# A local-attention block in which VectorE takes the statistics ahead of its clearing work, and sums M in two halves

## The chip, the cores and the metric

The kernel runs on 8 cores of one Trainium2 chip. Each core takes two of the sixteen sequences of 512 tokens and computes them alone; no core talks to another. The time is that of the slowest core, in device microseconds (us). Engines are named PE (TensorE, matrix multiply), DVE (VectorE), ACT (ScalarE), POOL (GpSimd) and SP (SyncE).

## What is computed

Six residual steps on x (16 x 512 x 128, float32). Only the fifth, the local attention, and the norm ahead of it concern the change:

```python
x = x + 0.5 * _L0_ffn_ref(_layernorm(x), ...)      # gated experts
x = x + _L0_attn_ref(_layernorm(x), ...)           # latent attention
x = x + 0.5 * _L0_ffn_ref(_layernorm(x), ...)
x = x + 0.5 * _L1_ffn_ref(_layernorm(x), ...)      # nearest prototypes
x = x + _L1_attn_ref(_layernorm(x), ...)           # local attention
x = x + 0.5 * _L1_ffn_ref(_layernorm(x), ...)

# _L1_attn_ref: 16 heads of 64, a first token, then windows of 16 tokens
qkv = xp @ w_qkv
kw, vw = 80 keys around each window, and the first token's key and value ahead of them
attn = stable_softmax(where(mask, mask_value, qw . kw))
attn = einsum('gh,bhnij->bgnij', w_th, attn)       # heads mixed
out = einsum('bhnij,bhnjd->bhnid', attn, vw)
out = concatenate([v of the first token, out]) @ w_out + b_out
```

The kernel folds the value weights, the mixing of heads and the output weights into one matrix per head, `M1` (128 x 16 heads x 128). The first token's value enters all heads alike, since each row of probabilities sums to one; its share of the output is that token times `M_sum`, the sum of `M1` over the heads.

## The kernel before

The program has two blocks with a barrier of all engines between them (line 2177). The first holds the latent attention and the feed-forward steps beside it, the second (`Local`) the local attention of both sequences, with the experts and prototypes that are left over beside it. Within a block each engine runs its own instruction list in the order in which the Python code writes it, and waits on semaphores for the others. `program` closes the first block with the prototype step of sequence 0, whose last instruction is DVE's addition to x (L531). Nothing of the second block starts before the barrier, since its buffers lie where those of the first lay.

At the start of the second block the engines do this:

- DVE (`Local.vector`, from L1798) clears five margins: all of `xnT` (1088 values a partition), the key margin of `qk` (512), `x_first` (256), `x_const` (2) and `zT` (16). Each memset counts the semaphore `cleared` up by one. It then sums M over the 16 heads in one reduction (L1804, 2048 values a partition) and counts `summed`. Only then does it take the norm of sequence 0: `vector_stats` (four bn_stats and six small operations; the last, L144, gives the variance), a wait for POOL, and `vector_apply` (L168, four operations).
- POOL (`Norm.pool_rstd`, L157) raises the variance to the power -1/2 between these two, and after the norm adds the output bias to x (`add_bias`, L1734).
- PE (`turn_norm`, L177) transposes the normed tokens, four matmuls against the identity. It waits for all five memsets ahead of that (L2018).
- ACT (`copy_norm`, L182) waits for all five memsets (L1853), copies the transposed tokens from PSUM into `xnT`, and copies one column of them into `x_const` and `x_first`.
- DVE (`windows`, L1762) writes the keys relative to the first token, `kwin`, in two operations.
- PE (`project`, L1932 and L1936) makes nine projections of the first half of the tokens, c = 0 to 7 from `xnT` and from `kwin`, and one of transposes. They go round four PSUM banks, and ACT (even ones) and DVE (odd ones) copy them out (L1691). The first two statistics of the experts' norm of the other sequence (`moe_bn`, L119) stand on DVE between `windows` and its first copy.

`M_sum` is read first by `project_out` (L2010), more than 50 us later. `x_const`, `x_first` and `zT` are read there too, and the margin of `qk` by the first scores.

Of the kernel before, what the change touches and what calls it, by code (L numbers as in the profile page):

```python
# [14 lines left out]
ALU = mybir.AluOpType  # L15
ACT = mybir.ActivationFunctionType
AX = mybir.AxisListType
# [3 lines left out]
NB, L, D = 16 // CORES, 512, 128  # L21
# [9 lines left out]
QW = 32  # L31
# [1522 lines left out]
class Local:  # L1554
# [199 lines left out]
    def vector(self, dve, side):  # L1754
        nc, m, norm = self.nc, self.m, self.norm

        def windows(b):

            dve.wait_ge(norm.out.sem, norm.out.at(b))
            xnT, kwin = self.xnT[:, b], self.kwin[:, b]  # L1760
            for i in (1, 0):
                nc.vector.tensor_scalar(kwin[:, :, i * QW:(i + 1) * QW], xnT[:, i * QW:i * QW + L].rearrange("p (w k) -> p w k", k=QW),  # L1762
                                               xnT[:, QW - 1:QW], None, ALU.subtract).then_inc(self.keys.sem, 1)
# [25 lines left out]
        def add(outs):  # L1789
            for job in outs:  # L1790
# [4 lines left out]
                xk = m.x[:, b * NT + k, :]  # L1795
                nc.vector.tensor_tensor(xk, xk, self.bank(job)[:, 0:D], ALU.add).then_inc(self.added.sem, 1)

        nc.vector.memset(self.xnT[:, :, :], 0.0).then_inc(self.cleared.sem, 1)  # L1798
        nc.vector.memset(self.qk[:, :, :, 1, 0:QW], 0.0).then_inc(self.cleared.sem, 1)
        nc.vector.memset(self.x_first[:, :, :], 0.0).then_inc(self.cleared.sem, 1)  # L1800
        nc.vector.memset(self.x_const[:, :, 0:1], 0.0).then_inc(self.cleared.sem, 1)
        nc.vector.memset(self.zT[:, :, 0:1], 0.0).then_inc(self.cleared.sem, 1)
        dve.wait_ge(*m.m1_ready)
        nc.vector.tensor_reduce(self.M_sum[:, :], m.M1[:, :, :].rearrange("p h o -> p o h"), AX.X, ALU.add).then_inc(self.summed.sem, 1)  # L1804
        dve.wait_ge(m.proto.done.sem, m.proto.done.at(0))
        norm.vector_stats(dve, 0, 0)
        norm.vector_apply(dve, 0, 0)
        windows(0)
        for n in range(NC + 1):
            if n % 2:  # L1810
                project(0, n)
            side.tick()
# [31 lines left out]
    def scalar(self, act, side):  # L1844
        nc, norm = self.nc, self.norm

        def project(b, n):
            act.wait_ge(self.proj.sem, self.proj.at(b, n + 1))
            self.copy_projection(nc.scalar.copy, b, n).then_inc(self.projected[False].sem, 1)

        def copy_norm(b):
            if b == 0:
                act.wait_ge(self.cleared.sem, 5)  # L1853
            norm.scalar(act, b, self.bank(("norm", b, 0)), self.xnT_of(b))
            act.wait_ge(norm.out.sem, norm.out.at(b))
            nc.scalar.copy(self.x_const[:, b, 1:1 + P], self.xnT[:, b, QW - 1:QW].broadcast_to([P, P]))
            nc.scalar.copy(self.x_first[:, b, 0:1], self.xnT[:, b, QW - 1:QW]).then_inc(self.first.sem, 1)

        def exponents(u):
            if u < self.UNITS:  # L1860
                v = u // 2
                if v >= self.PBUFS and u % 2 == 0:

                    act.wait_ge(self.turned.sem, self.turned.at(v - self.PBUFS))
                act.wait_ge(self.mx.sem, self.mx.at(u))
                for g in range(NG):
                    last = nc.scalar.activation(self.p[:, v % self.PBUFS, g, u % 2 * KW:(u % 2 + 1) * KW], self.scored(u)[:, g, :], ACT.Exp,  # L1867
                                                bias=self.nmax[:, u % 4, g:g + 1], accum_out=self.rsum[:, u % 4, g:g + 1])
                last.then_inc(self.exp.sem, 1)

        def copy_back(v):
            if 0 <= v < self.PAIRS and not self.by_dve(("turn", v, 0)):
                self.wait_for_back(act, v)
                self.copy_back(nc.scalar.copy, v).then_inc(self.back[False].sem, 1)

        def copy_z(u):
            if 0 <= u < self.UNITS and not self.by_dve(("attend", u, 0)):
                self.wait_for_z(act, u)
                self.copy_z(nc.scalar.copy, u).then_inc(self.z_sb[False].sem, 1)

        copy_norm(0)
        for n in range(NC + 1):
            if n % 2 == 0:
                project(0, n)
            side.tick()
        for s in range(self.STEPS):
            self.side_steps(side, s)
            for slot in range(self.SLOTS):
                for i in range(2):
                    if slot == self.ACT_EXP[i]:  # L1890
                        exponents(2 * s + i)
                if slot == self.ACT_BACK:
                    copy_back(s - 1)
                for i in range(2):
                    if slot == self.ACT_Z[i]:
                        copy_z(2 * (s - 1) + i)
                if (s, slot) == self.NORM_COPY:
                    copy_norm(1)
                for _, b, n in self.projections(self.ACT_PROJECT, s, slot):
                    if n % 2 == 0:  # L1900
                        project(b, n)
                side.tick()
        side.finish()
        side.start(self.m.after_local[1], 1)
        side.finish()

    def tensor(self, pe, side):
        nc, m, norm = self.nc, self.m, self.norm
# [10 lines left out]
        def turn_norm(b):  # L1919
            bank = take(("norm", b, 0))  # L1920
            keep_warm(nc, m, bank, self.WARM[b])
            norm.tensor(pe, b, bank)
# [77 lines left out]
        def project_out(jobs):  # L2000
            for job in jobs:
                _, b, k = job
                bank = take(job)
                u = b * NW + (k + 1) * self.WB - 1
                for dve in (True, False):
                    if self.copies("attend", dve, u):
                        pe.wait_ge(self.z_sb[dve].sem, self.copies("attend", dve, u))
                if k == 0:
                    pe.wait_ge(self.first.sem, self.first.at(b))
                    pe.wait_ge(self.summed.sem, 1)  # L2010
                    nc.tensor.matmul(bank[:, 0:D], self.x_first[:, b, :], m.M_first[:, :], start=True, stop=False)
                at = min(k, 1)
                nc.tensor.matmul(bank[:, 0:D], self.x_const[:, b, at:at + P], self.M_sum[:, :], start=(k > 0), stop=False)
                for h in range(H):
                    last = nc.tensor.matmul(bank[:, 0:D], self.zT[:, h, k * P:(k + 1) * P], m.M1[:, h, :], start=False, stop=(h == H - 1))  # L2015
                last.then_inc(self.o.sem, 1)

        pe.wait_ge(self.cleared.sem, 5)  # L2018
        turn_norm(0)
        for n in range(NC + 1):  # L2020
            project(("proj", 0, n))
            side.tick()
# [217 lines left out]
```

## Time and profile before

| | us |
|---|---|
| median of 2 runs | 475.56 (473.38 to 477.74) |
| profiled execution, its own time | 475.18 |
| its slowest core, span in the trace | 473.6 |
| spans of the eight cores | 468.0 to 473.6 |

| engine | busy us | share of the span |
|---|---|---|
| PE | 387.7 | 82% |
| PE weight load | 290.1 | 61% |
| ACT | 245.8 | 52% |
| DVE | 230.5 | 49% |
| POOL | 161.7 | 34% |

The profile is of one execution, on its slowest core, core 5. Between the last instruction of the trace and the execution's own time lie 475.18 - 473.6 = 1.6 us. PE is the busiest engine, but over the whole span its share says nothing about the 15 us in which the change sits: there PE stands still for most of the time.

### The profile page before, as it was taken

What the parts mean: (1) busy time and instruction counts of PE and PEld (TensorE: products, weight loads), DVE (VectorE), ACT (ScalarE), POOL (GpSimd) and SP (SyncE); (2) the same over time, 40 slices, a digit from 0 to 9 for tenths busy, and PEclk for the clock granted to TensorE, in tenths of its full rate; (3) what the DMA queues carried; (4) which work ended last, traced back from release to release, by engine and by line L of the source; (5) the groups of instructions that cost most, each with busy time, mean ns of one, the idle gap of its engine ahead of it and who ended that gap; (6) DMA issues with size and microseconds to landing.
All of it is one profiled execution on the core that took longest, in us unless ns stands there. A gap on an engine that the chain in (4) does not pass through costs nothing. (4 is left out here: it accounts for less than half of the span.)

```text
span 473.6 us, 11452 instructions; the slowest of 8 cores (468.0 to 473.6 us)
## 1 busy us (share of the span) xinstructions
PE 387.7 (82%) x3719; PEld 290.1 (61%) x3719; DVE 230.5 (49%) x650; ACT 245.8 (52%) x884; POOL 161.7 (34%) x228
## 2 busy tenths in 40 slices
PE   4995569979979987997777089959889998889795
PEld 3972256647757765655565076536667787767664
DVE  2215446565655467765662654536254344443341
ACT  1233546876857686885821135644266547663112
POOL 5114004875645375577630101432031212310010
PEclk9799666998988999998999589968999999889979
DMA  6920012212253452110000000000000000000000
GB/s 176 184 83 3 0 35 56 66 25 63 56 144 98 123 167 72 51 39 3 1 1 1 0 1 2 3 1 1 1 3 2 1 1 4 1 3 1 24 0 24
DMA packets 20521, 18.02 MB, mean 38 GB/s; under 512 B 7536, under 2 KB 15536, under 8 KB 20208
## 3 DMA queue, kind: packets, MB, share of 16 engines
q1 hardware_dynamic: 17584, 13.10, 11.1%
q10 hardware_dynamic: 2880, 4.19, 2.8%
q8 instruction: 32, 0.52, 0.5%
q14 instruction: 25, 0.20, 0.1%
HBM read 7.32 MB, written 2.62 MB: 21 GB/s over the span
## 5 line engine op out<-in xcount | busy, mean ns | idle before, releaser
L1412 POOL TENSOR_TENSOR latent_p<-latent_p,latent_rinv 128x512 f32<-128x512 f32 (+1 forms) x96 | 83.6, 899 | 76.5 <-DVE latent_rinv L1280 76.4
L1355 ACT ACTIVATE latent_p<-bank,latent_nmax 128x128 f32<-128x128 f32 (+3 forms) x128 | 67.3, 538 | 23.3 <-DVE latent_nmax L1275 22.1
L1275 DVE TENSOR_REDUCE latent_nmax<-bank 128x1 f32<-128x384 f32 (+3 forms) x88 | 55.5, 637 | 36.4 <-PE bank L1489 36.2
L1487 PE MATMUL bank<-latent_stack,q_stack 128*128 128x128 f32 (+3 forms) x128 | 51.4, 449 | 8.5 <-DVE lat L1259 6.1
L1499 PE MATMUL bank<-ident,latent_p 128*128 128x128 f32 x320 | 46.2, 285 | 9.6 <-POOL latent_p L1412 4.0
L1867 ACT ACTIVATE local_p<-bank,local_nmax 128x65 f32<-128x65 f32 x128 | 38.9, 325 | 21.7 <-DVE local_nmax L1772 21.7
L1729 POOL TENSOR_TENSOR local_p<-local_p,local_rinv 128x256 f32<-128x256 f32 x32 | 19.7, 617 | 85.5 <-DVE local_rinv L1777 85.5
L1499 PEld LDWEIGHTS bank<-ident,latent_p 128*128 128x128 f32 x320 | 37.0, 148 | 15.2 <-issue 15.0
L1363 ACT COPY latent_pT<-bank 128x512 f32<-128x512 f32 x56 | 32.1, 591 | 17.3 <-PE bank L1499 16.8
L1487 PEld LDWEIGHTS bank<-latent_stack,q_stack 128*128 128x128 f32 x128 | 26.4, 209 | 17.8 <-issue 17.6
L363 PE MATMUL bank<-expert_w,moe_xnT 128*128 128x512 f32 x64 | 34.5, 628 | 1.9 <-DVE x_res L228 1.3
L1512 PE MATMUL bank<-latent_pT,lat 128*32 128x128 f32 x640 | 26.0, 293 | 5.5 <-ACT latent_pT L1363 3.7
L1489 PE MATMUL bank<-causal,identb 128*128 128x128 bf16 x128 | 29.9, 241 | 0.0
L2015 PE MATMUL bank<-M,local_zT 128*128 128x128 f32 x256 | 29.9, 275 | 0.0
L228 DVE SCALAR_TENSOR_TENSOR x_res<-bank,moe_w,x_res 128x128 f32<-128x128 f32 x64 | 22.2, 347 | 15.2 <-PE bank L363 10.7
L2015 PEld LDWEIGHTS bank<-M,local_zT 128*128 128x128 f32 x256 | 29.2, 192 | 0.0
L50 PE MATMUL bank<-ident 128*128 128x128 f32 x164 | 24.9, 308 | 4.6 <-POOL ident L750 2.8
L1867 ACT ACTIVATION_READ_ACCUMULATOR local_p<-bank,local_nmax 128x1 f32 x128 | 27.5, 215 | 0.0
L50 PEld LDWEIGHTS bank<-ident 128*128 128x128 f32 x164 | 23.2, 220 | 6.5 <-issue 6.3
L1355 ACT ACTIVATION_READ_ACCUMULATOR latent_p<-bank,latent_nmax 128x1 f32 x128 | 27.0, 211 | 0.0
L1998 PE MATMUL bank<-local_pT,xwin 64*128 64x512 f32 (+1 forms) x64 | 20.6, 552 | 7.7 <-ACT local_pT L1702 7.7
L305 ACT ACTIVATE moe_part<-bank,moe_w 128x128 f32<-128x128 f32 x64 | 19.0, 373 | 13.5 <-PE bank L363 12.8
(233 smaller groups left out, 752.1 us busy)
## 6 DMA issues: line engine op xcount, KB each, us to landing
q_stack<-q_high SPq DMA_DIRECT2D x56, 64.0 KB, 2.0
q_stack<-q_low SPq DMA_DIRECT2D x56, 64.0 KB, 2.0
Wqk<-in_L_attn_w_qkv SPq DMA_DIRECT2D x2, 512.0 KB
products_per_g<-fold_buf ACTq DMA_DIRECT2D x1, 1024.0 KB, 6.1
rows_per_h<-products_per_g ACTq DMA_DIRECT2D x1, 1024.0 KB, 5.1
products_per_h<-fold_buf ACTq DMA_DIRECT2D x1, 1024.0 KB, 3.9
x_res<-in_L_attn_x_bld SPq DMA_DIRECT2D x2, 256.0 KB, 3.5
expert_w<-in_L_ffn_expert_w SPq DMA_DIRECT2D x1, 512.0 KB, 7.8
```

The costliest lines, as they stand in the source:

```text
L50: nc.tensor.matmul(bank[:, 0:P], m.ident[:, :], m.ident[:, :], start=True, stop=True)
L363: nc.tensor.matmul(m.side[half], self.xnT[:, k * P:(k + 1) * P], m.expert_w[:, half * L:(half + 1) * L], start=True, stop=True).then_inc(s ...
L1275: nc.vector.tensor_reduce(self.nmax[:, u % 2, j0:j1], self.scored(u, beat), AX.X, ALU.max, negate=True).then_inc(self.mx.sem, 1)
L1355: nc.scalar.activation(self.p[:, u % self.PBUFS, j, 0:n], self.scored(u, beat)[:, j - j0, :], ACT.Exp, bias=self.nmax[:, u % 2, j:j + 1], ...
L1363: nc.scalar.copy(self.pT[:, u % 2, k, :], self.bank(job)).then_inc(self.back[False].sem, 1)
L1412: last = nc.gpsimd.tensor_tensor(pu, pu, bc(self.rinv[:, u % 4, j:j + 2], 2, end - start), ALU.mult)
L1487: nc.tensor.matmul(bank[:, j - j0, :], self.qS[:, (b * NG + g) % 2, j, qb * P:(qb + 1) * P], self.latS[:, b, 0:(qb + 1) * P], start=True, ...
L1489: last = nc.tensor.matmul(bank[:, j - j0, qb * P:(qb + 1) * P], m.identb[:, :], m.causal[:, :], start=False, stop=True, skip_group_check=True)
L1499: last = nc.tensor.transpose(bank[:, j * P:(j + 1) * P], self.p[:, u % self.PBUFS, j, k * P:(k + 1) * P], m.ident[:, :])
L1512: last = nc.tensor.matmul(bank[j * LD:(j + 1) * LD, 0:P], self.lat[:, b, k, :], self.pT[:, u % 2, k, j * P:(j + 1) * P], start=(k == 0), s ...
L1867: last = nc.scalar.activation(self.p[:, v % self.PBUFS, g, u % 2 * KW:(u % 2 + 1) * KW], self.scored(u)[:, g, :], ACT.Exp, bias=self.nmax[ ...
L2015: last = nc.tensor.matmul(bank[:, 0:D], self.zT[:, h, k * P:(k + 1) * P], m.M1[:, h, :], start=False, stop=(h == H - 1))
```

## The change

DVE's order at the start of the second block is rewritten. The wait for x and `vector_stats` come first, then the memset of `xnT`, then `vector_apply`, the other four memsets, the first half of the sum of M (64 of 128 columns), `windows`, and the second half. Three waits change with it: ACT needs only the first memset for its copy into `xnT` and all five for the copies behind it; PE waits for the memsets behind `turn_norm` and not ahead of it; and `project_out` waits for both halves of the sum.

```diff
+        def sum_M(half):
+            at = slice(half * D // 2, (half + 1) * D // 2)
+            nc.vector.tensor_reduce(self.M_sum[:, at], m.M1[:, :, at].rearrange("p h o -> p o h"), AX.X, ALU.add).then_inc(self.summed.sem, 1)
+
+        dve.wait_ge(m.proto.done.sem, m.proto.done.at(0))
+        norm.vector_stats(dve, 0, 0)
         nc.vector.memset(self.xnT[:, :, :], 0.0).then_inc(self.cleared.sem, 1)
-        nc.vector.memset(self.qk[:, :, :, 1, 0:QW], 0.0).then_inc(self.cleared.sem, 1)
+        norm.vector_apply(dve, 0, 0)
         nc.vector.memset(self.x_first[:, :, :], 0.0).then_inc(self.cleared.sem, 1)
         nc.vector.memset(self.x_const[:, :, 0:1], 0.0).then_inc(self.cleared.sem, 1)
         nc.vector.memset(self.zT[:, :, 0:1], 0.0).then_inc(self.cleared.sem, 1)
+        nc.vector.memset(self.qk[:, :, :, 1, 0:QW], 0.0).then_inc(self.cleared.sem, 1)
         dve.wait_ge(*m.m1_ready)
-        nc.vector.tensor_reduce(self.M_sum[:, :], m.M1[:, :, :].rearrange("p h o -> p o h"), AX.X, ALU.add).then_inc(self.summed.sem, 1)
-        dve.wait_ge(m.proto.done.sem, m.proto.done.at(0))
-        norm.vector_stats(dve, 0, 0)
-        norm.vector_apply(dve, 0, 0)
+        sum_M(0)
         windows(0)
+        sum_M(1)
...
             if b == 0:
-                act.wait_ge(self.cleared.sem, 5)
+                act.wait_ge(self.cleared.sem, 1)
             norm.scalar(act, b, self.bank(("norm", b, 0)), self.xnT_of(b))
             act.wait_ge(norm.out.sem, norm.out.at(b))
+            act.wait_ge(self.cleared.sem, 5)
...
-                    pe.wait_ge(self.summed.sem, 1)
+                    pe.wait_ge(self.summed.sem, 2)
...
+        turn_norm(0)
         pe.wait_ge(self.cleared.sem, 5)
-        turn_norm(0)
```

How the instructions of DVE stand at the start of the second block, a - for before and a + for after (the branches are the block's entry):

```order
-L1798 MEMSET local_xnT 128x1088
-L1799 MEMSET local_qk 128x16x32
-L1800 MEMSET local_x_first 128x256
-L1801 MEMSET local_x_const 128x2
-L1802 MEMSET local_zT 128x16
-L1804 TENSOR_REDUCE local_M_sum<-M 128x128
+L2146 UNCONDITIONAL_BRANCH
+L2200 UNCONDITIONAL_BRANCH
 L119 BN_STATS local_bn<-x_res 128x6 x4
```

Six instructions no longer stand between the block's entry and the statistics. Where they went, on the same engine, from the end of the statistics (L144) to the first projection's copy (L1691):

```order
 L144 SCALAR_TENSOR_TENSOR local_var_eps<-local_sums 128x4
+L1804 MEMSET local_xnT 128x1088
 L168 TENSOR_SCALAR local_xn<-x_res,local_mean,local_rstd 128x128 x4
+L1806 MEMSET local_x_first 128x256
+L1807 MEMSET local_x_const 128x2
+L1808 MEMSET local_zT 128x16
+L1809 MEMSET local_qk 128x16x32
+L1800 TENSOR_REDUCE local_M_sum<-M 128x64
 L1762 TENSOR_SCALAR kwin<-local_xnT 128x16x32 x2
+L1800 TENSOR_REDUCE local_M_sum<-M 128x64
 L119 BN_STATS moe_bn<-x_res 128x6 x2
 L1691 COPY local_qk<-bank 128x2x256
```

The xnT memset lies between the variance and `vector_apply`, four memsets and half a sum between `vector_apply` and `windows`, the other half behind `windows`. On ACT, at the copy of the norm, the waits stand so:

```order
 L182 COPY local_xnT<-bank 128x512 [waits local_margins_cleared,local_xn_transposed]
-L1856 COPY local_x_const<-local_xnT 128x128 [waits local_xnT]
-L1857 COPY local_x_first<-local_xnT 128x1
+L1862 COPY local_x_const<-local_xnT 128x128 [waits local_xnT,local_margins_cleared]
+L1863 COPY local_x_first<-local_xnT 128x1
 L1691 COPY local_qk<-bank 128x2x256 [waits local_projections] x4
```

The order on ACT is the same; one wait has moved in part behind the first copy.

## Rows read from the trace of the kernel before

**Rows 1.** Cores: span, and mean granted clock of TensorE.

```profile
core 0: 468.0 us, clock 0.927
...
core 2: 470.8 us, clock 0.916
...
core 5: 473.6 us, clock 0.910
```

**Rows 2.** Timeline of DVE (start us, duration, line, tile, idle before).

```profile
259.76 0.96 DVE L1798 MEMSET local_xnT<- 128x1088 f32 x1 [1.16 <-DVEq L2177]
260.78 0.48 DVE L1799 MEMSET local_qk<- 128x512 f32 x1
...
261.49 3.56 DVE L1804 TENSOR_REDUCE local_M_sum<-M 128x128 f32<-128x2048 f32 x1
...
264.96 0.86 DVE L119 BATCH_NORM_STATS2 local_bn<-x_res 128x6 f32<-128x128 f32 x4
...
266.69 0.16 DVE L144 SCALAR_TENSOR_TENSOR local_var_eps<-local_sums 128x4 f32<-128x4 f32 x1
...
272.54 0.89 DVE L1762 TENSOR_SCALAR kwin<-local_xnT 128x512 f32<-128x512 f32 x2 [3.31 <-ACT local_xnT L182]
273.34 0.48 DVE L119 BATCH_NORM_STATS2 moe_bn<-x_res 128x6 f32<-128x128 f32 x2
276.43 0.69 DVE L1691 COPY local_qk<-bank 128x512 f32<-128x512 f32 x1 [2.62 <-PE bank L1936]
```

**Rows 3.** Chain of work that ended last (start us, length, what).

```profile
267.00 1.01 POOL local_rstd L157
...
268.12 1.13 DVE local_xn L168 x4
...
269.38 1.10 PE bank L177 x4
...
270.55 1.28 ACT L182
271.85 0.59 ACT local_xnT L182
...
272.58 1.19 PE bank L1932 x2
273.77 0.85 PE bank L1936 x2
...
279.35 0.43 PE bank L1936 x2
```

**Rows 4.** Timeline of PE, the last matmuls ahead of the barrier.

```profile
254.96 2.84 PE L607 MATMUL bank<-AT,proto_hwT 128*128 128x128 f32 x24
```

**Rows 5.** Core 5 by half-microseconds; behind POOL comes PE's granted clock.

```profile
262.50:263.00 0.50, 0.00 (x0) 0.00 (x0) 0.50 (x1) 0.00 (x0) 0.00 (x0) 0.56 0.00 0
...
276.00:276.50 0.50, 0.50 (x3) 0.38 (x3) 0.07 (x1) 0.00 (x0) 0.00 (x0) 0.79 0.00 0
```

**Rows 6.** The same view of core 5, two later stretches.

```profile
316.00:322.00 6.00, 6.00 (x83) 4.30 (x80) 1.50 (x5) 2.67 (x14) 1.50 (x2) 0.50 0.01 3
448.00:454.00 6.00, 4.21 (x16) 3.39 (x17) 0.67 (x3) 2.57 (x13) 0.00 (x0) 0.69 0.01 1
```

**Rows 7.** The same stretches of core 0.

```profile
316.00:322.00 6.00, 6.00 (x96) 4.34 (x93) 2.27 (x8) 3.20 (x18) 1.63 (x2) 0.88 0.01 3
448.00:454.00 6.00, 6.00 (x32) 4.09 (x33) 2.85 (x10) 0.82 (x4) 2.11 (x2) 1.00 0.00 0
```

**Rows 8.** Timeline of DVE, norm and windows of sequence 1.

```profile
346.16 1.26 DVE L168 TENSOR_SCALAR local_xn<-x_res,local_mean,local_rstd 128x128 f32<-128x128 f32 x4 [0.87 <-POOL local_rstd L157]
...
349.17 1.01 DVE L1762 TENSOR_SCALAR kwin<-local_xnT 128x512 f32<-128x512 f32 x2 [0.75 <-ACT local_xnT L182]
```

**Rows 9.** Timeline of POOL in that stretch.

```profile
345.96 0.61 POOL L1729 TENSOR_TENSOR local_p<-local_p,local_rinv 128x256 f32<-128x256 f32 x1
...
348.23 1.27 POOL L1734 TENSOR_TENSOR x_res<-x_res,b_out 128x512 f32<-128x512 f32 x1
```

## The prediction

> **What bounds the kernel at this place.** I read the cores view first. The slowest core needs 473.6 us [rows 1], and the execution's own time is 475.18, so 1.58 us lie outside the span. Over the whole span PE is the busiest engine, but the change sits right behind the barrier, so the timelines from 257 us on are what counts. There the reader should see one engine at a time at work. PE's last 24 matmuls ahead of the barrier end at 254.96 + 2.84 = 257.80 [rows 4], and its next work in the chain is the norm's transposes at 269.38 [rows 3], 11.6 us later. In that gap DVE starts its first memset at 259.76 and its statistics only at 264.96 [rows 2]. The chain of waits then goes straight through: DVE's statistics, POOL's rstd at 267.00, DVE's `vector_apply` at 268.12, PE's transposes, ACT's table load at 270.55 and copy at 271.85, PE's first projection at 272.58 [rows 3]. Each link is released by the one before. So in this stage the limit is a chain of single operations, and whatever stands ahead of the statistics on DVE is paid in full.
>
> Nothing else ends later here. Behind the barrier no engine has other work: the side work (`moe`) starts on DVE only behind `windows`, and no load is on its way that the block waits for. A shift at the block's start should therefore move all that follows.
>
> **What is taken out of the chain.** Five memsets and the sum of M stand ahead of the statistics: from 259.76 to 264.96 [rows 2], that is 5.20 us. In the new order none of them does. The statistics begin where the first memset began, except for their wait on the prototype step's x. DVE itself added to x before the barrier, so the wait is long satisfied; between two dependent small operations on DVE such a wait shows as about a tenth of a microsecond at most, and I take 0.1 for it. Gain so far 5.1 us.
>
> **What is put into the waits, one by one** (times of core 5, all with the statistics at 259.76).
>
> - *The xnT memset behind the variance.* The variance (L144) starts 266.69 - 264.96 = 1.73 us after the statistics do, and `vector_apply` 268.12 - 264.96 = 3.16 us after [rows 2, 3]; so at 261.49 and 262.92. The memset takes 260.78 - 259.76 = 1.02 us with its gap [rows 2]. Started at 261.6, it ends at 262.6, 0.3 us before POOL's result is there. Cost nothing, hidden under POOL's 1.01 us. Without that cover it would be 1.0 us.
> - *Four memsets behind `vector_apply`.* They take 261.49 - 260.78 = 0.71 us [rows 2], and start at 262.92 + 1.13 = 264.05. They end at 264.8.
> - *First half of the sum.* No row shows a reduction of this form at half size. The whole took 264.96 - 261.49 = 3.47 us [rows 2] for 2048 values; the half is at least zero and at most the whole. I take 1.74, since a memset of 1088 values against one of 512 (0.96 against 0.48) says that the time goes with the count. It ends at 266.5. `windows` can start at 272.54 - 5.20 = 267.3, so 0.8 us are left. If the half took all of 3.47, it would end at 268.2, 0.9 late. But PE first runs a projection from `xnT` alone and reads `kwin` only at 273.77 [rows 3], 0.8 us after the first of the two `windows` operations is through (272.54 + 0.45); so at that bound only some 0.1 us would be lost.
> - *Second half, behind `windows`.* DVE is free of `windows` at 273.34, works 0.48 us on the experts' statistics and then waits 2.62 us for PE before its first copy [rows 2]. 1.74 us fit into it and leave 0.9. At the upper bound of 3.47 the copy would be 0.85 late, and with the 0.9 of the first half under 1.8. This copy frees a bank that PE asks for only four projections later, and the pairs of matmuls in between take 0.85 or 0.43 us each, so I set at most 0.5 us for it. Queued behind the second half on DVE are the experts' statistics; their next reader comes several copies later.
> - *The moved waits.* PE's wait for the five memsets now stands behind the transposes, and ACT's behind the first copy. All five are done at 264.8. The transposes run from 269.38 - 5.20 = 264.2 and ACT's copy ends at 267.2, so both waits are open before they are reached. Had the memsets not been ready, PE's first projection would be next in line. Cost nothing. ACT's table load (1.28 us [rows 3]) stays where it was, released by PE's transposes, since the copy it belongs to still waits for them.
> - *POOL's bias addition* now runs beside memsets and half a sum. In sequence 1 two DVE operations beside POOL took 1.26 against 1.13 us and 1.01 against 0.89 [rows 2, 3, 8, 9], 0.12 or 0.13 more each. The 0.8 us left ahead of `windows` hold that.
>
> Sum: 5.20 - 0.10 = **5.1 us** less, from 475.18 to **470.1 us**. The profiled run lies 0.4 below the median of 475.56 of the two runs; by that median it would be 470.5.
>
> **PE's clock.** On core 5 the granted clock fell from full (2.4 GHz) to half (1.2 GHz): 0.56 on average from 262.5 to 263.0 puts the fall at 262.56 [rows 5], 4.8 us after PE's last matmul. The transposes would now come at 264.2, after 6.4 us of rest instead of 11.6, still 1.6 us behind the fall. So I don't expect the clock to be kept, and the transposes stay at 1.10 us. The rise is at 276.2 [rows 5], 3.6 us behind the first projection. Until then a pair of projection matmuls takes 0.85 us, afterwards 0.43 [rows 3]. Whether the rise comes at the same distance I can't read; each microsecond that it comes earlier or later is worth half a microsecond. I take no change and give it 0.9 to either side.
>
> **A rule against the sum.** For POOL's rstd beside a long DVE memset no row exists; the nearest are those of sequence 1, where the DVE operation overlapped POOL's by 0.41 and 0.33 us and lost 0.13 and 0.12 [rows 3, 8, 9]. If POOL in its turn were held until the memset ends at 262.6, rstd would start 0.8 late (261.8 to 262.6) and the chain with it: 470.9 us. The Trainium skill ("SBUF — State Buffer", the section "SBUF: two separate sides") says that the pair of ports that DVE and GpSimd share is locked by whichever instruction starts first, for its whole length, and the other fully blocks. By that the two operations of sequence 1 would have lost 0.41 and 0.33 us; the rows show a third of it. The rule covers only DVE instructions that need both ports or have two SBUF inputs, and no run here shows whether a memset is one.
>
> **The rivals.**
>
> 1. *As summed:* 470.1 us, with its own range of 469.0 to 471.3 for the clock's 0.9 and the small terms. Chance 0.60.
> 2. *POOL held by the memset:* 0.8 of the gain is lost, 470.9. For it speaks that the two now run together for the first time; against it the mild loss in sequence 1. Chance 0.08.
> 3. *No late clock dips on the slowest core.* Core 5 ran at 0.50 from 316 to 322 us and at 0.69 from 448 to 454, where core 0 had 0.88 and 1.00 [rows 6, 7]. Core 5 ends 5.6 us behind core 0 and 2.8 behind core 2 [rows 1]. Where such dips fall depends on where the clock's changes meet PE's pauses, and a shift of 5 us moves that. If no core has both, the slowest is like core 2: 470.8 + 1.6 - 5.1 = 467.3. Chance 0.12.
> 4. *A dip more:* one like that from 316 to 322 costs (0.88 - 0.50) x 6 = 2.3 us, so 472.4. Chance 0.12.
> 5. *Nothing is gained:* another engine isn't ready after the barrier. POOL was first needed at 267.0 and would now be at 261.8; no row shows what it does in between. Full loss gives 475.2. All engines leave the same barrier and DVE needs 1.16 us for it, so POOL would have to need over 3. Chance 0.03.
> 6. *Slower:* the clock doesn't rise in the first projections. A pair costs 0.85 - 0.43 = 0.42 us more at half clock, so it decides from 5.1 / 0.42 = 12 pairs on, about all that PE does between the rise at 276.2 and the end of these projections near 281.5. Were the next transposes, the first scores and the projection behind them at half clock too, some three pairs' worth, the time would be 470.1 + 15 x 0.42 = 476.4. For it speaks that core 5 stayed at 0.50 for the whole of 316 to 322 with PE busy all six microseconds [rows 6]; against it that the projections are back to back here, and the clock rose in them. Chance 0.05.
>
> **How the numbers follow.** The likeliest case gives 470.1. Case 3 reaches down to 467.3 and case 4 up to 472.4; with the clock's margin on top the range is 467.0 to 473.0, and it leaves out cases 5 and 6 and the far edges of 3 and 4, under 2 in 10. A measurement of this kernel can tell about 2% from no change, which is 9.5 us; this change holds 5.2 us in all, so within 2% gets 0.94. Faster by over 2% would need the dips to vanish on all cores and more: 0.04. Slower by over 2%: 0.02.
>
> **What the profile after would show.** Right: the first bn_stats of the block on DVE about 1.2 us behind the barrier; the xnT memset finished before rstd; `windows` still waiting for ACT; half a sum of 1.7 to 1.8 us; DVE still waiting for PE ahead of its first copy; the distance from the block's first DVE instruction to the first projection 7.6 us instead of 12.8 (272.58 - 259.76). Wrong: rstd starting more than 0.4 us behind the variance or longer than 1.01; `windows` released by DVE itself; the clock's rise far from 3.6 us behind the first projection, or other dips on the slowest core.

## The result, and the profile after

The kernel became slower where I had forecast a small gain: 487.58 us (median of 11 runs, 487.21 to 488.21) against 477.62 (10 runs, 473.38 to 481.34), a ratio of 1.0223 with an interval of 1.0182 to 1.0265. This ratio leaves out slow runs, those in which one half of the chip ran over 1% behind the other or which lay over 1.5% above the kernel's fastest; the two medians by themselves give 1.021. The predicted range ended at 473.0. The profiled execution took 487.58 itself. The cores view, to be read against [rows 1], already tells that this isn't a shift of all cores (span of each core, mean granted clock of TensorE):

```profile
core 0: 485.5 us, clock 0.870
core 1: 485.2 us, clock 0.863
core 2: 468.8 us, clock 0.920
core 3: 470.4 us, clock 0.898
core 4: 467.1 us, clock 0.920
core 5: 465.6 us, clock 0.934
core 6: 485.4 us, clock 0.863
core 7: 485.6 us, clock 0.870
```

Four cores finish where I had expected all of them, at 465.6 to 470.4. The other four are 15 to 20 us behind, with a lower clock, and they come as the pairs 0/1 and 6/7. In all 12 executions of this set (the profiled one included) between one and three such pairs ended at 483.7 to 486.2 us, in eight different choices of pairs, and the other cores at 463.9 to 470.4.

**The local steps came as worked out.** DVE's timeline on core 7 answers to [rows 2]:

```profile
260.93 0.87 DVE L119 BATCH_NORM_STATS2 local_bn<-x_res 128x6 f32<-128x128 f32 x4 [0.98 <-DVEq L2183]
...
263.01 0.96 DVE L1804 MEMSET local_xnT<- 128x1088 f32 x1 [0.18 <-DVE local_var_eps L144]
264.10 1.12 DVE L168 TENSOR_SCALAR local_xn<-x_res,local_mean,local_rstd 128x128 f32<-128x128 f32 x4
...
265.98 1.75 DVE L1800 TENSOR_REDUCE local_M_sum<-M 128x64 f32<-128x1024 f32 x1
268.52 0.88 DVE L1762 TENSOR_SCALAR kwin<-local_xnT 128x512 f32<-128x512 f32 x2 [0.79 <-ACT local_xnT L182]
269.32 1.89 DVE L1800 TENSOR_REDUCE local_M_sum<-M 128x64 f32<-128x1024 f32 x1
...
272.20 0.69 DVE L1691 COPY local_qk<-bank 128x512 f32<-128x512 f32 x1 [0.59 <-PE bank L1942]
```

DVE still waits at both places: 0.79 us for ACT ahead of `windows`, 0.59 us for PE ahead of the first copy. The chain of waits of the same core answers to [rows 3]:

```profile
262.99 1.02 POOL local_rstd L157
...
264.10 1.13 DVE local_xn L168 x4
...
265.36 1.10 PE bank L177 x4
...
266.54 1.28 ACT L182
267.83 0.59 ACT local_xnT L182
...
268.56 1.19 PE bank L1938 x2
269.75 0.85 PE bank L1942 x2
270.61 0.85 PE bank L1938 x2
271.46 0.63 PE bank L1942 x2
272.09 0.43 PE bank L1938 x2
...
275.54 0.48 PE bank L1938 x2
276.02 0.52 PE bank L1942 x2
```

The first projection starts 268.56 - 260.93 = 7.63 us behind the block's first DVE instruction, instead of 12.8. A pair of projection matmuls takes 0.85 us, from 272.09 on 0.43, as before. The last two lines are new. The first of these pairs spans the change, and from 276.0 on a pair takes 0.52, a duration that the kernel before has at neither of its clock levels.

**Where the time went.** The view by stretch of core 7 (us; busy time of PE, PEld, DVE, ACT, POOL with instruction counts; then PE's granted clock):

```profile
268.00:271.00 3.00, 2.44 (x6) 2.01 (x7) 2.48 (x3) 1.11 (x4) 0.00 (x0) 0.50 0.03 5
271.50:272.00 0.50, 0.50 (x3) 0.39 (x3) 0.10 (x1) 0.00 (x0) 0.00 (x0) 0.77 0.00 0
272.00:275.00 3.00, 3.00 (x16) 2.64 (x15) 2.30 (x10) 0.81 (x2) 0.15 (x1) 1.00 0.00 0
275.50:276.00 0.50, 0.50 (x4) 0.43 (x3) 0.35 (x1) 0.00 (x0) 0.37 (x1) 0.86 0.00 0
276.00:300.00 24.00, 22.45 (x209) 15.74 (x208) 10.38 (x31) 11.23 (x48) 3.60 (x6) 0.81 0.00 1
324.00:346.00 22.00, 19.26 (x166) 14.42 (x164) 8.22 (x26) 5.69 (x23) 2.08 (x3) 0.81 0.00 1
352.00:430.00 78.00, 73.32 (x944) 59.85 (x942) 29.29 (x88) 41.26 (x196) 14.00 (x21) 0.81 0.01 2
439.00:460.00 21.00, 20.01 (x141) 15.83 (x139) 6.77 (x21) 4.18 (x8) 1.62 (x2) 1.00 0.05 14
```

And core 4 of the same execution:

```profile
276.00:300.00 24.00, 22.11 (x215) 14.46 (x216) 11.80 (x35) 14.21 (x63) 6.22 (x11) 1.00 0.01 2
352.00:430.00 78.00, 71.87 (x987) 57.16 (x986) 32.61 (x97) 44.44 (x200) 15.23 (x23) 0.96 0.01 2
```

Core 7 rises from half to full clock like the others, holds it for about four microseconds, and is then granted 0.81, between the two levels I had reckoned with. (The 0.77 from 271.5 to 272.0 puts the rise at 271.7.) On cores 0, 1, 6 and 7 the 0.81 begins at 275.1 to 275.6 us and ends only at 438 us: some 145 of 162 us are at 0.81 (the rest is half clock), with PE busy for over 90% of most of it. Then full clock is back. Cores 2 to 5 have no such stretch. I call the beginning of it "the drop". Its price is about 485.6 - 468.4 = 17.2 us, against a core that ran the same instructions without it on another chip (468.4 is core 0 of e9 below); against the four cores of the same execution that were spared it is 15 to 20 us. That is more than the 5.1 us gained, so the kernel loses.

### The profile page after: what moved, and what is told of

Its sections match the earlier page's. It is cut to its first block and busy times, and to the rows that moved or that the text cites. A ratio compares the mean times of both kernels' runs of the same rounds, so it can differ in the third digit from the quotient of the medians.

```text
span 485.5 us, 11455 instructions; the slowest of 8 cores (465.6 to 485.6 us)
## 1 busy us (share of the span) xinstructions
PE 405.5 (84%) x3719; PEld 303.1 (62%) x3719; DVE 230.2 (47%) x651; ACT 245.7 (51%) x884; POOL 161.7 (33%) x228
## 5 line engine op out<-in xcount | busy, mean ns | idle before, releaser
L1499 PEld LDWEIGHTS bank<-ident,latent_p 128*128 128x128 f32 x320 | 36.0, 145 | 17.3 <-issue 17.1
L363 PE MATMUL bank<-expert_w,moe_xnT 128*128 128x512 f32 x64 | 36.0, 653 | 1.9 <-DVE x_res L228 1.3
L2021 PE MATMUL bank<-M,local_zT 128*128 128x128 f32 x256 | 34.8, 303 | 0.0
L2021 PEld LDWEIGHTS bank<-M,local_zT 128*128 128x128 f32 x256 | 34.3, 220 | 0.0
L1512 PE MATMUL bank<-latent_pT,lat 128*32 128x128 f32 x640 | 25.0, 285 | 5.5 <-ACT latent_pT L1363 3.8
L2004 PE MATMUL bank<-local_pT,xwin 64*128 64x512 f32 (+1 forms) x64 | 23.2, 616 | 7.1 <-ACT local_pT L1702 7.1
```

The source lines that it names most:

```text
L363: nc.tensor.matmul(m.side[half], self.xnT[:, k * P:(k + 1) * P], m.expert_w[:, half * L:(half + 1) * L], start=True, stop=True).then_inc(s ...
L1499: last = nc.tensor.transpose(bank[:, j * P:(j + 1) * P], self.p[:, u % self.PBUFS, j, k * P:(k + 1) * P], m.ident[:, :])
L2004: nc.tensor.matmul(z, self.xwin[k, b, w // 2, :], pT, start=True, stop=True).then_inc(self.z.sem, 1)
```

## The experiments

The experiments used four chips, and each group names its own; the chip of the first set isn't named and may be one of the four. "Drops" counts the executions in which a pair of cores ended at 482 us or later with a mean clock of 0.84 to 0.88 (477 and 0.85 to 0.89 for the changed kernel with the filler). It is a count by end times: the clock in time order is known only for the one execution of each run whose trace was kept, and where that one dropped (first set, e14, e16, e17) it shows the 0.81.

Left out of this count are the executions of over 490.5 us, up to 517, with mean clocks down to 0.77 on some cores. No trace of one was kept. The limit is arbitrary: of the executions left out, the kernel before at 492.19 has cores 0 and 1 at 0.86, and e1 at 495.79 has cores 6 and 7 at 484.8 and 486.2 us with 0.87 and 0.86, like a drop, while e13 at 490.17 is counted. The lowest mean clocks, 0.77 to 0.80, are near what 0.81 in place of 1.00 over the whole span would give (0.92 falls to 0.76, an estimate from the undisturbed cores), so these executions may be the same level begun earlier; that isn't shown. The table gives them in brackets; with them counted the comparisons below keep their direction.

| run | chip | edit | median us (n) | ratio to before (interval) | drops |
|---|---|---|---|---|---|
| the changed kernel, first set | not named | none | 487.58 (11) | 1.0223 (1.0182 to 1.0265) | 12 of 12 |
| e1 | 7 | changed, statistics 2.0 us later | 475.14 (11) | 0.996 (0.9911 to 1.0009) | 0 [1] |
| e2 | 7 | changed, 4.1 us later | 475.86 (10) | 0.998 (0.9951 to 1.0009) | 0 [1] |
| e3 | 7 | changed, 6.3 us later | 478.94 (11) | 1.0064 (1.0025 to 1.0103) | 0 [1] |
| e4 | 7 | before, 2.1 us later | 479.1 (10) | 1.0075 (1.0038 to 1.0112) | 0 |
| e5 | 11 | changed, as it is | 471.6 (4) | 0.9867 (0.9788 to 0.9945) | 1 |
| e6 | 11 | changed, a pause in the projections | 471.3 (4) | 0.9872 (0.981 to 0.9934) | 0 |
| e7 | 11 | before, filler matmuls | 479.37 (10) | 1.0034 (0.9991 to 1.0076) | 3 [1] |
| e8 | 11 | changed, 0.4 us later | 474.72 (10) | 0.9974 (0.9934 to 1.0013) | 0 [1] |
| e9 | 9 | changed, as it is | 471.19 (12) | 0.992 (0.9884 to 0.9957) | 0 |
| e10 | 9 | pause | 469.09 (6) | 0.99 (0.9841 to 0.9958) | 0 |
| e11 | 9 | changed, filler | 466.41 (6) | 0.9833 (0.9777 to 0.9889) | 0 |
| e12 | 9 | changed, zeros | 471.43 (13) | 0.9913 (0.9878 to 0.9947) | 0 |
| e13 | 13 | changed, as it is | 486.31 (5) | none | 2 [1] |
| e14 | 13 | changed, filler | 486.09 (7) | 1.0222 (1.0173 to 1.027) | 7 |
| e15 | 13 | changed, as it is | 486.61 (5) | none | 3 |
| e16 | 13 | pause | 484.68 (7) | 0.985 (0.9775 to 0.9924), of its runs without a drop | 3 [1] |
| e17 | 13 | filler | 486.44 (5) | 1.0169 (1.0078 to 1.026) | 5 |
| e18 | 13 | filler and zeros | 467.52 (5) | 0.9797 (0.9742 to 0.9851) | 0 |

The kernel before, run beside them, had medians of 477.35 to 477.89. It dropped once in 73 executions on chips 7, 11 and 9 [and 6 of the left-out kind] and in none of 17 on chip 13 [1]. In the first set it had none in 10.

**Distance: chip 7.** What had changed around the clock's rise is PE's rest ahead of the transposes: 6.2 us after the change, 11.6 before. Clearing part of `zT` ahead of the statistics gives back the rest in steps without changing the order of anything else. The memset of four heads has a row of 1.76 us, those of eight and twelve 3.47 and 5.18; but each four heads more lengthened the rest by 2.13 us, so the rows show less than such a memset costs.

```diff
+        nc.vector.memset(self.zT[:, 0:4, 1:1 + L], 0.0)
         dve.wait_ge(m.proto.done.sem, m.proto.done.at(0))
         norm.vector_stats(dve, 0, 0)
```

e2 has 0:8 there, e3 0:12. e4 has the line with 0:4 ahead of the first memset of the kernel before.

> The changed kernel with one more memset on DVE (4 heads of zT, a buffer not yet in use, 2048 values, about 1.7 us) at the block's start, ahead of the statistics. In the changed kernel pairs of cores drop to a granted clock of 0.81 at 275 us, some 4 us after the rise to full clock, and hold it to 438 us; those cores end at 485 us, the others at 466 to 470. Theory REST: the drop comes since PE rests only 6.2 us ahead of the transposes instead of 11.6. Then with 7.9 us of rest fewer cores drop, the time lies between: 475 to 488. Theory PHASE: the drop comes since the block's start meets the clock's changes so that PE's clock rises 3.2 us behind the first projection instead of 3.6 to 4.8. Then 1.7 us move it away: no drop, 470 to 473 us. Theory ORDER: DVE's sum of M beside PE's projections brings it. Then nothing changes: 489 us.

> As the run before with 8 heads, 4096 values, about 3.4 us. REST: 9.6 us of rest, nearly what it was, so hardly any core drops: about 473 to 478. [...] ORDER: 491 us, as in each run with this order.

> As the run before with 12 heads, 6144 values, about 5.1 us: the new order, but every engine starts its work of the block when it did before the change. REST: no drop, about 475 to 477. PHASE: no drop, about 475 to 477. ORDER: the drop to 0.81 in each execution, 492 us.

> [...] REST: no drop, 477 + 1.7 = 479. ORDER: no drop, 479. [...]

The rests were 8.2, 10.3, 12.5 and 13.7 us, longer than the recorded expectations had them. No execution was counted as a drop, though one of e1, left out, looks like one. I first read this as a threshold in the rest between 6.2 and 8.2 us. The group lacked the changed kernel itself as a control on that chip, so it could not carry that reading, as the next group showed. What it does show is the price of the delay: e3, whose rest is 0.9 us longer than that of the kernel before (12.5 against 11.6), takes 1.3 us more, and e4 adds 1.5 us to the kernel before for 2.1 us of rest.

**The control, a pause, a filler, a small delay: chip 11.** e5 is the changed kernel. e6 lets PE wait for the copy of projection 4 ahead of projection 5. e7 is the kernel before with eight matmuls of the identity between transposes and projections, so that PE is busy there while the rest stays 11.6.

```diff
         for n in range(NC + 1):
+            if n == 5:
+                pe.wait_ge(*self.projected_at(0, n - 1))
             project(("proj", 0, n))
```

```diff
         turn_norm(0)
+        keep_warm(nc, m, self.psJ[1], 8)
         for n in range(NC + 1):
```

e8 is e1 with 0:1, 0.4 us.

> The changed kernel again, word for word, as the control beside the three below. Both theories that are left expect the drop of the granted clock to 0.81 in each execution, in whole pairs of cores (0 and 1, 2 and 3, ...), and 487 to 488 us. If it comes out at 470 to 475 here, the drop is not the kernel's and all that follows falls.

> The changed kernel with one more wait on PE: the sixth projection of the first nine (n = 5) also waits for ACT's copy of the fifth, which makes PE stand still for some 0.8 us in the middle of its full-clock run; the rest ahead of the transposes stays 6.2 us. Theory REST (a rest of 6.2 us is too short, 8.2 us was enough): the drop to 0.81 comes as before, 488 us. Theory RUN: it comes since the clock rises 3.1 us behind the first projection instead of 3.6 to 4.9, so that both cores of a pair run matmuls at full clock without a pause for over 6 us instead of some 5. Then the pause takes it away in most executions: 470 to 474 us.

> The kernel before the change with eight matmuls of the identity put on PE behind the norm's transposes, into a bank that the first projection overwrites, so that PE is busy in the 2 us in which it waits for ACT. The rest ahead of the transposes stays 11.6 us. The extra work should bring the rise of the clock forward, from 3.6 to 4.9 us behind the first projection to about its start or 1.5 us behind it. REST: no drop to 0.81, and some 1 to 1.5 us are gained by the early rise: 476. RUN: the full-clock run gets 8 us long, so the drop comes, about 490 us.

> The changed kernel with a memset of 512 values (1 head of zT, about 0.45 us) ahead of the statistics: rest 6.9 us. REST: between 6.2 (always a drop) and 8.2 (none), so drops in part of the executions or as always: median anywhere from 474 to 488. RUN: the rise should come 2.5 us behind the first projection, the full-clock run gets longer, and the drop comes always: 488.

e5 says that the same kernel need not drop: the very kernel of the first set ran at 471.56, 471.64 and 470.81, and only its fourth execution had a pair (4/5) at 484.8 and 485.5 and took 487.23. So e1 to e4 had told nothing of the rest. (Whether it is the chip that differs or the moment, no run separates, as each chip was used at one time only.) e7 does: with the long rest kept, 3 of 10 executions dropped (489.26, 488.87 and 487.94, with the pairs 2/3, 2/3 and 0/1), where the kernel before had none in 19 on this chip and one in 73 on three. A short rest isn't needed. What the filler changed is that PE reaches full clock with the first projection (0.5 us ahead of it to 1.7 behind, instead of 3.6 to 4.8 behind in the profile of before), so that about four microseconds more of them run at it. It also sets the first projection back by 0.7 to 1.1 us. e8 had no drop, but its clock rose 5.2 to 6.2 us behind the first projection on five of eight cores (3.0 to 3.5 on seven of eight after the change), and it took 3.1 us more than e5. With one drop in e5's four executions, e6 and e8 can't tell anything about the drop.

**Zeros, and the filler in the changed kernel: chip 9.** e9 is the changed kernel, e10 is e6 again, e11 puts the filler of e7 into the changed kernel. e12 makes ACT write zeros for the normed tokens, so that the local attention is left out of the result and the output is wrong:

```diff
-            norm.scalar(act, b, self.bank(("norm", b, 0)), self.xnT_of(b))
+            act.wait_ge(norm.turned.sem, norm.turned.at(b))
+            nc.scalar.activation(self.xnT_of(b), self.bank(("norm", b, 0))[:, 0:L], ACT.Copy, scale=0.0).then_inc(norm.out.sem, 1)
```

> The changed kernel a third time, word for word. It gave 487 us in 11 of 11 executions in the first measurement and 471 in three of four, 487 in one, in the second, on another chip. Theory CHIP: whether pairs of cores drop to a granted clock of 0.81 is a matter of the chip, with this kernel near the edge on all. Then this set is again mostly of one kind, 471 or 487, with few in between. Theory CHANCE: each execution draws anew, with a chance of about 12 in 15; then this set is mixed.

> The changed kernel with the sixth projection waiting for ACT's copy of the fifth (a pause of PE of some 0.8 us in the full-clock run), as in e6_pause, which had no drop in four executions. Theory RUN (both cores of a pair, full clock, no pause for 6 us): no drop, 470 to 474 us, also where the changed kernel drops. Theory MARGIN (the drop needs only more matmul work in the seconds before, not an unbroken run): as many drops as the changed kernel has on this chip.

> The changed kernel with eight matmuls of the identity behind the norm's transposes, as in e7_before_fill, which had a pair of cores at 485 to 487 us in three of ten executions where the kernel before has hardly any. RUN: the rise comes at about the first projection, the full-clock run gets over 8 us long, and more executions drop than of the changed kernel in this set; those without a drop end at 469 to 470. If the fill brings no more drops than the changed kernel has here, RUN falls.

> The changed kernel with ACT's copy of the transposed tokens scaled by zero in the local block: all projections, scores and keys of this block are computed from zeros (the experts, prototypes and all before are left as they are). The same instructions at the same times. Theory CURRENT: the drop to 0.81 answers to the current that the multiplications draw, so with zeros it never comes: 470 to 473 us. Theory SCHEDULE: it answers to PE's activity alone; then as many drops as the changed kernel has here.

Nothing dropped in 37 executions, so this group can't tell anything apart for the drop: zeros and pause met no drop to prevent. It gives what the change is worth without one, and what zeros do to the time otherwise, which is nothing (471.43 against 471.19). The cores view of e9:

```profile
core 0: 468.4 us, clock 0.920
...
core 4: 468.8 us, clock 0.920
...
core 7: 469.5 us, clock 0.905
```

Cores 4 and 5 of the kernel before, in the profile that the prediction was made from, had both later dips [rows 6] and spans of 473.4 and 473.6; cores 0 to 6 of e9 have the same two and spans of 467.1 to 468.9, median 468.4. That is 4.5 to 6.5 us less, 5.1 at the median, where the sum said 5.1. The cores differ in their other stretches at half clock, so this agrees with the sum without testing its last tenths. The medians differ by 477.49 - 471.19 = 6.3. e11 is the fastest version here, 466.41: on seven of eight cores its clock rises 0.5 to 0.8 us ahead of the first projection. That is 3.7 us earlier than in e9 and worth half of it; the rest of the 4.8 us comes later, where the granted clock from 275 to 438 us is 0.96 on average on these cores and 0.94 on seven cores of e9. e10, with the pause, is 2.1 us faster than e9 in the same way (0.95).

**Chip 13: changed kernel and filler, then all four side by side.** e13 and e14 ran in one group, e15 to e18 in the next on the same chip. e18 is e17 with the edit of e12.

> The changed kernel, word for word, on whichever chip this falls to. Theory CHIP: all executions of one kind: 471 (no drop) or 487 (pairs of cores at 0.81). Theory CHANCE is nearly out: 11 of 11 in one set and 1 of 16 in two others would hardly come from one chance. If the drops come here, the kernel before should have none at 487 in the same set, as in the first measurement, where its highest of 10 was 481.

> The changed kernel with eight matmuls of the identity behind the norm's transposes, on the same chip: 466 to 467 us where nothing drops, as in e11_after_fill. Where the changed kernel drops: by theory RUN (the longer the full-clock run, the sooner) it drops too, 482 to 487; by theory PHASE (the place of the rise against the projections, 3.1 us behind the first) it does not, since its rise lies 0.7 us ahead of the first projection.

> The changed kernel, word for word, as the control for the pause version. On a chip that drops: 484 to 487 us in many executions; on one that doesn't: 471.

> The changed kernel with the sixth projection waiting for ACT's copy of the fifth. Theory RUN: clearly fewer executions with a drop than the changed kernel beside it, on a chip that drops. Theory MARGIN (matmul work over a longer time decides, a pause of 0.8 us doesn't matter): as many. On a chip that doesn't drop: 469 to 471 for both, and nothing is told apart.

> The changed kernel with eight matmuls of the identity behind the norm's transposes, the control for the zeros: 484 to 487 us with drops from 272 us on where the chip drops, 466 where it doesn't.

> The filler version with ACT's copy of the transposed tokens scaled by zero, so that the projections, scores and keys of the local block are computed from zeros; all instructions stand and take what they did. Theory CURRENT: no drop from 272 us on, also where the filler version has it: 466 to 470 us. Theory SCHEDULE: drops as in the filler version.

This chip drops, and here the candidates come apart. One more thing shows here first: the kept traces of e13 (474.96 us) and e15 (474.62), not counted as drops, have the 0.81 too, on cores 4 and 5 and from 424.4 to 424.9 us on. Core 5 of e13:

```profile
276.00:300.00 24.00, 22.30 (x220) 14.89 (x220) 12.39 (x36) 13.72 (x60) 5.03 (x9) 1.00 0.00 1
425.00:449.00 24.00, 21.68 (x137) 18.20 (x136) 6.44 (x20) 5.23 (x15) 1.01 (x1) 0.81 0.04 12
```

These cores end at 472.2 to 473.4 us and are the slowest of theirs. So the level can also come late and cost little, and the count of drops is one of early ones only. Whether the kernel before has such late ones on this chip isn't known, since no trace of it was kept there.

*Data.* e17 and e18 run the same instructions in the same order, but for ACT's two copies of the normed tokens (0.59 us in e17), which in e18 scale by zero (0.60); what differs is the values in the matmuls that follow. With tokens 5 of 5 executions dropped, with zeros 0 of 5. The view by stretch of e17, core 5:

```profile
268.00:268.50 0.50, 0.50 (x5) 0.50 (x5) 0.00 (x0) 0.42 (x1) 0.00 (x0) 0.64 0.00 0
...
272.50:273.00 0.50, 0.50 (x4) 0.45 (x3) 0.40 (x4) 0.00 (x0) 0.00 (x0) 1.00 0.00 0
273.00:273.50 0.50, 0.50 (x4) 0.44 (x3) 0.39 (x4) 0.00 (x0) 0.00 (x0) 0.89 0.00 0
273.50:274.00 0.50, 0.50 (x4) 0.42 (x3) 0.50 (x2) 0.34 (x1) 0.00 (x0) 0.81 0.00 0
...
276.00:300.00 24.00, 22.46 (x208) 15.42 (x207) 10.29 (x30) 11.00 (x48) 3.60 (x6) 0.81 0.01 2
...
352.00:430.00 78.00, 72.61 (x989) 58.27 (x989) 29.52 (x90) 40.49 (x186) 14.61 (x22) 0.81 0.01 2
```

and of e18, core 5:

```profile
272.50:273.00 0.50, 0.50 (x4) 0.44 (x3) 0.50 (x2) 0.38 (x1) 0.00 (x0) 1.00 0.00 0
273.00:273.50 0.50, 0.50 (x4) 0.43 (x3) 0.19 (x3) 0.21 (x1) 0.17 (x1) 1.00 0.00 0
273.50:274.00 0.50, 0.50 (x4) 0.45 (x3) 0.50 (x1) 0.00 (x0) 0.50 (x1) 1.00 0.00 0
...
276.00:300.00 24.00, 22.47 (x216) 14.52 (x217) 11.43 (x34) 14.21 (x64) 6.24 (x11) 1.00 0.01 2
...
352.00:430.00 78.00, 72.69 (x998) 57.86 (x995) 32.09 (x96) 42.64 (x194) 14.60 (x22) 0.96 0.01 2
```

*How much runs at full clock.* On this chip the kernel before dropped in none of 17 executions, the changed kernel in 5 of 10 (e13, e15), the changed kernel with the filler in 12 of 12 (e14, e17). That is the order in which the clock rises ever earlier against the first projection: 3.6 to 4.8 us behind it in the kernel before (its profile is not of this chip); 2.9 to 3.6 behind on most cores of the changed one; 0.5 to 0.8 ahead on most cores with the filler (core 5 of e17 above: rise at 268.4, first projection at 269.05). The 3 of 10 of e7 fit in. So the earlier the clock rises against the dense stretch, the more often it drops. That it is the amount of full-clock work which decides is my reading of these counts and not shown; the chance itself was only counted, in 10 to 17 executions each, and no run measured a current.

*A break.* e16 dropped in 3 of 7 executions, with one of the left-out kind; the changed kernel without the pause in 5 of 10, also with one left out. Counts this small can't tell the two apart. PE's timeline of core 2 of e16 (start us, duration, line, tile, idle before):

```profile
272.91 0.59 PE L1942 MATMUL bank<-kwin,Wqk 128*128 128x256 f32 x2
274.44 0.67 PE L1938 MATMUL bank<-local_xnT,Wqk 128*128 128x256 f32 x2 [0.93 <-ACT local_qk L1691]
274.94 0.69 PE L1942 MATMUL bank<-kwin,Wqk 128*128 128x256 f32 x2
275.45 0.70 PE L1938 MATMUL bank<-local_xnT,Wqk 128*128 128x256 f32 x2
```

The pause is there, 0.93 us, and the matmuls go over from 0.59 to 0.70 behind it (each row overlaps the next; from start to start they lie 0.43 apart ahead of the pause and 0.50 to 0.53 behind it). A break of 0.93 us doesn't prevent the drop; whether it makes it rarer isn't shown.

## Why the prediction was wrong

- **What is taken out, 5.20 us less 0.10.** Right. The first projection came at 7.63 us for 7.6 forecast, and the spans of comparable cores differ by 4.5 to 6.5, median 5.1 (e9).
- **The xnT memset behind the variance.** Right in its cost, with less cover than worked out: DVE took 0.18 us to start it, and it ended at 263.97, 0.03 us ahead of rstd's end instead of the 0.3 of the sum. That it still cost nothing was partly luck.
- **The two halves of the sum.** 1.75 and 1.89 us for 1.74; 0.8 us left ahead of `windows` as forecast, 0.59 ahead of the first copy for 0.9.
- **The moved waits and POOL's bias.** They cost nothing: transposes, copy and projection follow each other in the chain as before.
- **Rival 2.** It had the memset start ahead of rstd and hold it. On core 7 rstd started first, at 262.99, and ran 1.01 us; the memset ran from 263.01 to 263.97, for 0.96 us as before. Neither held the other, but the order that the rival needed didn't occur, so rstd behind a memset under way stays untested.
- **PE's clock: the step that failed.** It took the clock to be at full or at half, asked only when it rises, and gave that 0.9 us to either side; a dip more was worth 2.3. What came was a third level, 0.81, for 145 us. 145 us at 0.81 do the matmuls of 145 x 0.81 = 117 us at full clock, so the level could cost up to 28 us; 17.2 were measured. PE doesn't work all of that time (22.45 of 24 us, 19.26 of 22), and core 4 too had only 0.96 on average from 352 to 430; how much each makes up wasn't worked out. Everything in the range and the chances rested on this step, so 487.58 lay outside both. Rival 6, the slower one, had a clock that stays low at the start; the projections were the right place, the mechanism was another.
- **The place of the clock's rise** was taken from core 5 alone, 3.6 us behind the first projection. After the change it is 3.0 to 3.5 on seven cores and 5.5 on core 5; in the kernel before it was 3.6 on two cores and 4.1 to 4.8 on six. That small gain belongs to the same step.
- **The later dips.** Case 3 and case 4 had the slowest core decide. Seven of the eight cores of e9 have the long stretch at half clock, which only cores 4 and 5 had before. So the median of the eight cores went only from 470.0 in the profile of before to 468.4 in e9's, while the slowest core went from 473.6 to 469.5.
- **The chip.** The prediction had nothing on it. On chips 9 and 11 the change runs at 0.992 and 0.9867 of before, where a range of 467.0 to 473.0 holds the medians 471.19 and 471.6; in the first set and in half the executions on chip 13 it doesn't hold.

**Open.** Why drops take pairs of cores, and why the 0.81 comes at 275 us in one execution and at 424 in another. The chip of the first set isn't named, and whether it is the chips that differ or the moments no run can tell. Counted from each core's own start, the pairs that dropped in the profile after had their first projections within 0.3 us of each other, the others 1.7 and 2.2 apart; but the kernel before has cores 4 and 5 within 0.1 without a drop, and in e14 the pairs 0/1, 4/5 and 6/7 dropped with 0.9 to 1.3 between them, so this doesn't decide it. The delays of e1 and e8 weren't tried on a chip that drops. No version that was run beats the kernel before on every chip: the fastest without a drop, the filler, is at 466.41 on chip 9 and at 486 on chip 13, where the kernel before is at 477.

## What to carry to other kernels

Sum the chain as done here, but then ask what PE does right behind the stall that is removed: if it is a dense stretch at full clock on all cores, a few microseconds gained can be paid with a lower clock for a hundred. Look for a granted clock between the two levels (here 0.81) in the view by stretch, core by core, and measure such a change on more than one chip, with the unchanged edit as a control in each group. An ablation that zeroes data also takes away this loss, so it doesn't tell what the removed computation costs.

## What the runs showed of the hardware that I had not expected

- TensorE's granted clock went from 1.00 to 0.81 four microseconds behind its rise (on core 7 at 275.6, rise at 271.7; with the filler, e14 and e17, 3.4 to 6.7 behind), stayed there for 145 of the next 162 us, apart from stretches at 0.50, and returned to 1.00 at 438. fp32 projection pairs took 0.43, 0.52 and 0.85 us at 1.00, 0.81 and 0.50. In e13 and e15 it came on two cores only at 424 us.
- It befell cores in pairs (0/1, 2/3, 4/5, 6/7), one to three of them in an execution in the first set, all four in two of five executions of e17.
- It depends on the data (the filler version 5 of 5, the same with zeros 0 of 5, on one chip). Its frequency also differs by set for the same kernel: 12 of 12 in the first, 5 of 10 on chip 13, 1 of 4 on chip 11 and 0 of 12 on chip 9.
- A DVE memset costs more than its row shows: rows of 1.76, 3.47 and 5.18 us for 2048, 4096 and 6144 values (e1, e2, e3), and rests of PE of 8.21, 10.34 and 12.48 us, so 2.13 us for each 2048 values.
- Eight filler matmuls during ACT's table load brought the rise to 0.5 to 0.8 us ahead of the first projection on seven of eight cores, and the version with them is 4.8 us faster (471.19 to 466.41) on a chip where nothing dropped.
